# A selective-scan stage: dt x of each step's last tile moved from GpSimd to VectorE, and each half of D built by one instruction

## What was changed

GpSimd no longer makes dtx of the tiles that are third in their step (16 of 48). VectorE makes them, behind the third scan of the tile before, into the same buffer and with the same semaphore. D of each half is built by one instruction of 2048 elements per partition (PARTS = 1, so PT = 32), behind the first scan of its quad.

```diff
-    PARTS = 4
+    PARTS = 1
     PT = NTB // PARTS
...
-                if j == 2 and X + 1 < TILES:
+                if j == 2 and X + 1 < TILES and (X + 1) % DB < DB - 1:
                     make_dtx(X + 1)
...
         @block.vector
...
+            def make_dtx(X):
+                dve.wait_ge(dt_loaded[X % DT_RING], 32 * (X // DT_RING + 1))
+                dve.wait_ge(x_loaded[X % DT_RING], 32 * (X // DT_RING + 1))
+                dve.wait_ge(u_done, (X - 1) * 4)
+                nc.vector.tensor_tensor(dtx2[:, X % 2, :], dt2[:, X % DT_RING, :], x2[:, X % DT_RING, :], ALU.mult
+                                        ).then_inc(dtx_done[X % DB], 1)
+
             for U in range(UNITS):
                 scan(U)
+                X, n = divmod(U, NG * NP)
+                if n == 2 and X % DB == DB - 2:
+                    make_dtx(X + 1)
                 statistics_behind(U)
                 G, np = divmod(U, NP)
                 step, quad = divmod(G, SQ)
-                if quad < NG and np < 2:
-                    build_d(step, quad, 2 * np)
-                    build_d(step, quad, 2 * np + 1)
+                if quad < NG and np == 0:
+                    build_d(step, quad, 0)
```

## The program it belongs to

```python
xs = jnp.stack([x0, x1, x0[..., ::-1], x1[..., ::-1]], axis=1)
x_dbl = jnp.einsum('bkdl,kcd->bkcl', xs, x_proj_w)
dts, Bs, Cs = jnp.split(x_dbl, [r, r + n], axis=2)
dts = jax.nn.softplus(jnp.einsum('bkrl,kdr->bkdl', dts, dt_projs_w) + dt_projs_b[None, :, :, None])
As = -jnp.exp(A_logs).reshape(K, d, n)

def step(hs, inp):
    xt, dt, Bt, Ct = inp
    dA = jnp.exp(dt[..., None] * As)
    hs = hs * dA + (dt * xt)[..., None] * Bt[:, :, None, :]
    y = jnp.einsum('bkdn,bkn->bkd', hs, Ct)
    return (hs, y)
```

## Baseline

| | |
|---|---|
| time, median of 3 runs | 1322.33 us (1321.32 to 1325.1) |
| profiled execution: its own time | 1321.05 us |
| profiled execution: span of the slowest core | 1319.3 us (cores 1312.0 to 1319.3) |
| busy PE, PEld, DVE | 971.6, 731.3, 1109.4 us |
| busy ACT, POOL | 955.2, 1034.5 us |

### Its profile

The page is one execution under the profiler, slowest core; times in us unless marked ns, Lnnn a source line. Parts: engine busy times, 40 slices in busy tenths (PEclk is TensorE's granted clock), DMA queues, the critical chain, the costliest instruction groups (busy, mean ns, idle before and its releaser), DMA issues. The chain is left out here.

```text
span 1319.3 us, 39452 instructions; the slowest of 8 cores (1312.0 to 1319.3 us)
## 1 busy us (share of the span) xinstructions
PE 971.6 (74%) x16950; PEld 731.3 (55%) x16950; DVE 1109.4 (84%) x984; ACT 955.2 (72%) x1371; POOL 1034.5 (78%) x365
## 2 busy tenths in 40 slices
PE   5985026787878686768678787877887878789775
PEld 2331015675767575656566665666666656665463
DVE  2980047999999899999999899998999999996877
ACT  3448116888878697978888887987897978797234
POOL 0000049999999999999999999999999999973204
PEclk9999558899989899999999988998999999899866
DMA  3129985748484847575766868576666787511001
GB/s 73 36 64 290 292 172 128 166 95 175 92 167 97 160 108 168 118 147 119 140 118 151 165 119 162 134 156 125 150 152 150 160 141 153 103 37 34 1 1 48
DMA packets 133460, 167.12 MB, mean 127 GB/s; under 512 B 99654, under 2 KB 101414, under 8 KB 132006
## 3 DMA queue, kind: packets, MB, share of 16 engines
q1 hardware_dynamic: 132422, 154.12, 54.8%
q10 hardware_dynamic: 864, 10.49, 2.4%
HBM read 132.56 MB, written 31.98 MB: 125 GB/s over the span
## 5 line engine op out<-in xcount | busy, mean ns | idle before, releaser
L758 POOL TENSOR_TENSOR u<-dtx,reps 128x2048 f32<-128x2048 f32 x192 | 881.1, 4659 | 15.8 <-DMA reps<-rows 13.6
L806 DVE TENSOR_TENSOR_SCAN arena<-dA,state,u 128x1024 f32<-128x1024 f32 x288 | 657.4, 2330 | 32.9 <-POOL u L758 22.9
L926 PE MATMUL pT<-ident,arena 128*128 128x128 f32 x3072 | 482.2, 304 | 150.4 <-ACT hT L863 74.5
L857 ACT ACTIVATE dA<-dt,Aneg 128x1024 f32<-128x1024 f32 x384 | 431.6, 1124 | 162.9 <-DVE arena L806 135.0
L926 PEld LDWEIGHTS pT<-ident,arena 128*128 128x128 f32 x3072 | 405.5, 197 | 216.0 <-ACT hT L863 99.9
L863 ACT ACTIVATE hT<-pT 128x512 f32<-128x512 f32 x768 | 417.5, 595 | 54.4 <-PE pT L926 53.6
L939 PE MATMUL ybank<-hT,arena 128*32 128x64 f32 x12288 | 282.9, 229 | 125.8 <-ACT hT L863 91.3
L939 PEld LDWEIGHTS ybank<-hT,arena 128*32 128x32 f32 x12288 | 204.3, 113 | 195.1 <-ACT hT L863 125.7
L806 DVE TENSOR_TENSOR_SCAN arena<-dA,u 128x1024 f32<-128x1024 f32 x96 | 213.6, 2272 | 62.7 <-POOL u L758 60.8
L747 POOL TENSOR_TENSOR dtx<-dt,x 128x1024 f32<-128x1024 f32 x48 | 118.0, 2459 | 168.6 <-DMA x<-xs 168.6
L788 DVE TENSOR_TENSOR arena<-pmask,ccol 128x512 f32<-128x512 f32 x128 | 80.8, 672 | 6.0 <-PE ybank L939 5.9
(11 more groups left out here) (149 smaller groups left out, 560.2 us busy)
## 6 DMA issues: line engine op xcount, KB each, us to landing
reps<-rows SPq DMA_DIRECT2D x256, 256.0 KB, 8.0
dt<-dts SPq DMA_DIRECT2D x96, 256.0 KB, 5.1
x<-xs SPq DMA_DIRECT2D x96, 256.0 KB, 5.5
ytok<-yout SPq DMA_DIRECT2D x144, 64.0 KB, 3.5
dts<-arena ACTq DMA_DIRECT2D x4, 2048.0 KB, 28.2
yprev<-ytok SPq DMA_DIRECT2D x96, 64.0 KB, 4.3
xs<-reps SPq DMA_DIRECT2D x8, 384.0 KB, 3.0
xs<-arena SPq DMA_DIRECT2D x2, 1536.0 KB, 12.8
```

The lines of the kernel that those rows point to most:

```text
L758: nc.gpsimd.tensor_tensor(u[:, P % UP, :, :], dtx2[:, X % 2, :].unsqueeze(1).broadcast_to([128, 2, SEG]), reps[:, rep_slot(step, j), :, :] ...
L806: nc.vector.tensor_tensor_scan(h[:, G % HQ, np, turn], dA[:, U % 2, turn], u[:, U // 2 % UP, U % 2, turn], state[:, col:col + 1] if step % ...
L857: nc.scalar.activation(dA[:, U % 2, :], dt2[:, X % DT_RING, :], ACT.Exp, scale=keep["Aneg"][:, col:col + 1]).then_inc(exp_done, 1)
L926: last = nc.tensor.transpose(pT[:, n % 2, m * 128:(m + 1) * 128], quad[:, 4 * b + m:NP * SEG:TB], keep["ident"][:, :])
```

## Timing with the edit

Run time went up by 2.3%.

The changed kernel takes 1352.87 us (1352.68 to 1356.19) against 1322.09 us: slower, by a ratio of 1.0234 with a 95% interval of 1.0212 to 1.0257, or about 31 us. All runs of both kernels were fast ones. The slowest core of the profiled execution spans 1350.9 us.

A forecast was written before the change was run, and what follows sets the result against it. GpSimd was taken as the bound, VectorE less than 5% behind. VectorE's 37 us of waits for u vanish, less 14.5 us of added VectorE work: a gain of 22.5 us, giving 1299 us, range 1286 to 1311.

The forecast's parts named there:

- the price of the product on VectorE: VectorE's 16 moved products dt x: 1.28 us each, from a row with two SBUF operands and this length, 20.5 us more.
- GpSimd set the pace: In the stretch shown, GpSimd is the bound, busy all 170 us; VectorE, busy 162, is second, less than 5% behind.
- 39 us of work were to leave GpSimd: GpSimd loses 16 of its 48 products dt x, 2.46 us each, 39 us in all.
- VectorE's waits for u could vanish: VectorE's waits for u, 31.6 us in the profile, about 37 us over 1000 us of scans, can vanish.
- D by one instruction would save about 6 us of VectorE: Building D on VectorE: one instruction of 2048 elements, 2.50 us against 2.69 for four, saves 32 x 0.19 = 6 us.
- GpSimd would not wait for the product itself: VectorE builds the product before the last scans of the tile ahead, so GpSimd, at most three pairs ahead, should not wait.
- the two engines come out nearly even: After the change GpSimd and VectorE would be nearly even, at a gain of 22.5 us.
- The way to the other side: New product slows products u or waits for loads; nothing of 37 us recovered, VectorE's 14.5 us remain: about 1337 us; slower 0.04.

## Afterwards

### Why the prediction was wrong

**The main cause.** The change made the kernel slower because VectorE's new product dt x, which reads both operands from SBUF, stands still until the product u that GpSimd is running has ended. It takes 3.72 us on average (1.2 to 6.3) instead of about 1.2, and VectorE, less than 5% behind GpSimd before (busy 162 against 170 of 170 us), becomes the bound. In a version in which these sixteen instructions take one operand from PSUM (they add the mask to dt instead of multiplying by x), with length, place and waits unchanged, each of them took 1.19 us, and the time went from 1352.9 us to 1304.7 us, below the 1325.1 us that the kernel before took beside it. The Trainium skill, "SBUF — State Buffer", section "Who interferes with whom", says that a VectorE instruction with two SBUF inputs contends with a GpSimd instruction that reads SBUF, and that the one that comes second blocks fully; the traces agree, with 1.19 us against 3.72, but for one of the sixteen places, where GpSimd's next u went ahead of a product that was already waiting.

**The step that failed** is the price of the product on VectorE. In the forecast of 1299 us it stood at 1.28 us, 16 x 1.28 = 20.5 us, from the instruction of the convolution ahead of the scans (line 321), which has two SBUF operands and the same length. Its 32 instructions start between 33 and 94 us, where GpSimd had nothing to do, as its row of the page of the kernel before shows (each digit is the busy share of 33 us in tenths):

```profile
POOL 0000049999999999999999999999999999973204
```

So that row could not show what the same form costs beside a GpSimd that is busy for 170 of 170 us. Measured: 59.5 us in all, 39 us more. Groups of the kernel before that are needed for the sum that follows:

```profile
L758 POOL TENSOR_TENSOR u<-dtx,reps 128x2048 f32<-128x2048 f32 x192 | 881.1, 4659 | 15.8 <-DMA reps<-rows 13.6
L806 DVE TENSOR_TENSOR_SCAN arena<-dA,state,u 128x1024 f32<-128x1024 f32 x288 | 657.4, 2330 | 32.9 <-POOL u L758 22.9
...
L806 DVE TENSOR_TENSOR_SCAN arena<-dA,u 128x1024 f32<-128x1024 f32 x96 | 213.6, 2272 | 62.7 <-POOL u L758 60.8
```

What VectorE's time did, from the groups of its lines before and after (us):

| VectorE | before | after | difference |
|---|---|---|---|
| products dt x | 0 | 59.5 | +59.5 |
| building D | 80.8 | 72.6 | -8.2 |
| idle before D (waits for TensorE) | 6.0 | 15.0 | +9.0 |
| idle before the scans | 32.9 + 62.7 = 95.6 | 15.4 + 52.2 = 67.6 | -28.0 |
| sum | | | +32.3 |

The span grew by 1350.9 - 1319.3 = 31.6 us. The scans themselves went from 871.0 to 865.7 us, and the two profiles are of different cores, so the sum is good to some us. As means over the eight cores the terms are +65.2, -8.2, +5.2 and -30.9 us, with -6.4 for the scans: 25 us, where the mean span grew by 27. The slowest core had the shortest products of the eight (59.5 us; the longest came to 72.2), so the wait of the products makes every core slower, but not this one the slowest.

**What held.**
- That GpSimd set the pace: with D by one instruction alone VectorE had 8 us less to do and the time stayed as it was (1324.9 against 1325.1 us). 39 us of work were to leave GpSimd, and 118.0 - 76.1 = 42 us did.
- That VectorE's waits for u could vanish: between 300 and 1150 us they fell from 31.6 to 3.4 us. The forecast scaled them to 37 us; all idle time before the scans fell by 28 us.
- That D by one instruction would save about 6 us of VectorE: it saved 8.2.
- That GpSimd would not wait for the product itself: none of its waits is put down to it. It waited for the scans that the product held up, 44.9 us against 2.2 before.
- That with the product at its own length the two engines come out nearly even, at a gain of some 22 us: the version with one operand in PSUM gained 20 us (GpSimd 169 and VectorE 166 of 170 us).

**What was missed besides.** VectorE's idle time before D, which waits for TensorE, rose from 6 to 15 us on the slowest cores, and the forecast had no term for it. As a mean of the eight cores it was 3.0 us before and 2.6 with D by one instruction alone, but 8.2 in the changed kernel, 8.3 with the products moved alone and 7.4 with one operand in PSUM: it comes with the products on VectorE, whether they stand still or not, and not with the single instruction. The granted clock of TensorE (a mean over the run and the cores, between its levels of 1.2 and 2.4 GHz) was 0.89 of the higher level in the changed kernel against 0.91 before; with one operand in PSUM it was 0.92 and the waits were there all the same, so they come without a lower clock too. What brings them is open.

**The way to the other side** was named at about 1337 us, inside the chance of 0.10 that was left to "the same" and "slower": that the new product, reading both operands from SBUF beside GpSimd, slows the products u, or waits for its loads, so that nothing is recovered. The meeting place was right and the victim wrong. u did not get longer (4.66 us before, 4.57 after); the product of VectorE did, on the engine that was next to the bound. A wait of half a u per product, an estimate for products that begin at any moment of a u, makes 16 x 4.66 / 2 = 37 us on VectorE; measured were 39 us above the forecast's 20.5 on the slowest core, and 45 as the mean of the eight.

### What to carry to other kernels

Before an elementwise instruction is moved from a busy GpSimd to VectorE, look at where its operands lie: with both in SBUF, its price here was its own 1.1 to 1.2 us plus what was left of GpSimd's running instruction (once a whole further one too), while with one in PSUM it was 1.19 us alone. A duration is to be taken from a stretch in which the same neighbours are at work. And a busy share is not work: VectorE showed 166 of 170 us busy both in the slow version, where the moved product mostly stood still, and in the fast one, where it ran; the spread of one line's durations (1198/3667/6285 against 1189/1192/1195 ns) told them apart.

### What the runs showed of the hardware that was not expected

The exclusion goes by whole instructions and both ways. GpSimd's copy of the states, 0.20 us long at 795.62 us, took 1.20 us where it came behind VectorE's product (220.92 to 222.12 us, with the product ending at 222.07). With one of the product's operands in PSUM no copy on any of the eight cores took more than 0.52 us.

Being first to wait does not always help. The product that began at 795.10 us was waiting when a u ended at 795.69 us; the states' copy and a whole further u (795.77 to 800.30 us) went ahead of it, and it ended at 801.39 us, 1.09 us after that u. This was 1 of the 16 products of this core. Over all eight cores of this kernel and of the one with the products moved alone, 23 of 256 products were passed in this way, 2 went first, and 231 ended 1.08 to 1.22 us after the GpSimd instruction that was running at their start. All 23 had waited less than 0.7 us when that instruction ended, as had 16 of the 231; the others of the 231 had waited longer. What decides it was not tried.

VectorE instructions with one operand in PSUM showed no such wait beside GpSimd: the single instruction for D, which reads the mask there, took 2.26 to 2.29 us each time in the changed kernel, and the scans, which read dA there, 2.26 to 2.35 us before and after.
